# Rotary K and Q of a fused transformer kernel: one projection instead of two, and a move by DMA to the 64-row layout

**Profile.** One profiled execution on the slowest core, in us unless ns is written; L12 is line 12 of the kernel. 1 busy time (PEld: TensorE's weight loads), 2 busy tenths in 40 slices (PEclk: granted clock), 3 DMA queues, 4 the chain that ended last, 5 costly groups with the idle time before them and its releaser, 6 DMA issues.

```text
span 281.4 us, 6400 instructions; the slowest of 8 cores (278.5 to 281.4 us)
## 1 busy us (share of the span) xinstructions
PE 243.7 (87%) x2395; PEld 175.6 (62%) x2395; DVE 215.3 (77%) x467; ACT 132.4 (47%) x236; POOL 128.7 (46%) x151
## 2 busy tenths in 40 slices
PE   8794946889999999899999999598799976895894
PEld 6652722457677586475868777387556765673673
DVE  2338698989999998978998997658754887587782
ACT  3563363366767827737445655652253315031321
POOL 3134705478476762976848151253223876130121
PEclk9999779999999999999999999799999998898999
DMA  6994203980300000000000000000000000000001
GB/s 146 298 263 117 80 2 72 219 164 3 79 3 2 0 2 2 0 2 1 2 3 2 2 0 2 0 3 2 0 0 2 1 2 0 2 0 1 4 8 28
DMA packets 11384, 10.74 MB, mean 38 GB/s; under 512 B 1350, under 2 KB 10066, under 8 KB 11226
## 3 DMA queue, kind: packets, MB, share of 16 engines
q1 hardware_dynamic: 11194, 10.27, 14.8%
q10 hardware_dynamic: 160, 0.07, 0.1%
HBM read 10.03 MB, written 0.31 MB: 37 GB/s over the span
## 4 chain that ended last, share of the span: by engine, by line
PE 50%; DVE 24%; issue 9%; DVEq 6%; ACT 5%; POOL 2%; DMA 1%; POOLq 1%; ACTq 1%
PE ps_s L547 8%; PE ps_m L590 5%; PE ps_m L448 4%; PE ps_m L450 4%; PE ps_m L449 4%; DVE nmx L948 3%; PE ps_o L566 3%; PE ps_m L601 3%; DVE rcs L930 3%; PE ps_s L541 3%; PE ps_o L568 2%; PE ps_o L567 2%; PE ps_m L518 2%; PE ps_m L615 2%; PE ps_m L659 2%
## 5 line engine op out<-in xcount | busy, mean ns | idle before, releaser
L590 PE MATMUL ps_m<-blank 128*128 128x256 f16 x447 | 59.2, 282 | 16.5 <-DVE rcs L930 5.1
L590 PEld LDWEIGHTS ps_m<-blank 128*128 128x128 f16 x447 | 42.8, 101 | 29.1 <-DVE rcs L930 5.9
L346 POOL TENSOR_TENSOR p_lo<-probs 128x512 f16<-128x512 f32 x38 | 40.3, 1075 | 28.4 <-ACT probs L766 28.4
L766 ACT ACTIVATE probs<-ps_s 128x1024 f32<-128x1024 f32 x32 | 32.6, 1019 | 18.7 <-PE ps_s L547 16.9
L948 DVE TENSOR_REDUCE nmx<-ps_m 128x2 f32<-128x1024 f32 x32 | 38.6, 1217 | 2.2 <-PE ps_m L518 1.6
L547 PE MATMUL ps_s<-q,k 64*128 64x256 f32 x256 | 33.8, 384 | 0.0
L547 PEld LDWEIGHTS ps_s<-q,k 64*128 64x128 f32 x256 | 25.2, 192 | 3.2
L566 PE MATMUL ps_o<-v_hi,probs 128*128 128x65 f16 x256 | 26.6, 196 | 0.0
L567 PE MATMUL ps_o<-v_lo,probs 128*128 128x64 f16 x256 | 26.4, 194 | 0.0
L566 PEld LDWEIGHTS ps_o<-v_hi,probs 128*128 128x128 bf16 x256 | 23.6, 99 | 4.4 <-issue 3.8
L568 PE MATMUL ps_o<-v_hi,p_lo 128*128 128x65 f16 x256 | 26.3, 195 | 0.0
(11 more groups left out here) (220 smaller groups left out, 562.9 us busy)
## 6 DMA issues: line engine op xcount, KB each, us to landing
table<-modulation SPq DMA_DIRECT2D x2, 1280.0 KB, 13.1
x_all<-in_x SPq DMA_DIRECT2D x8, 256.0 KB, 9.2
probs<-in_wq SPq DMA_DIRECT2D x1, 1024.0 KB, 11.9
cossin<-in_cossin SPq DMA_DIRECT2D x1, 512.0 KB, 9.1
wo<-in_wo SPq DMA_DIRECT2D x1, 512.0 KB, 7.5
probs<-in_wkv SPq DMA_DIRECT2D x1, 384.0 KB, 6.4
rcs<-in_wmod SPq DMA_DIRECT2D x1, 384.0 KB, 11.9
f_w<-in_wd SPq DMA_DIRECT2D x2, 176.0 KB, 3.6
```

The costliest lines, as they stand in the source:

```text
L346: return engine.tensor_tensor(lo, p, p.bitcast(BF16)[:, 1:2 * L:2], ALU.subtract)
L590: nc.tensor.matmul(ps_m[:, passed % 2, 1, 0:256], blank[:, 0:128], blank[:], start=True, stop=True)
L766: nc.scalar.activation(probs[:, s0:s0 + 2, 2 * u:2 * u + 2, :].rearrange("p r k c -> p r (k c)"), ps_s[:], ACT.Exp, scale=DH0 ** -0.5).the ...
```

**Timings so far.**

| what | before |
|---|---|
| time, median of 3 (lowest to highest) | 283.92 us (282.85 to 284.51) |
| the profiled execution: time, span | 283.27 us, 281.4 us |
| TensorE busy | 243.7 us (87%), 2395 matmuls |
| VectorE busy | 215.3 us (77%) |
| ScalarE busy | 132.4 us (47%) |
| GpSimd busy | 128.7 us (46%) |
| TensorE share of the chain that ended last | 50% |
| VectorE share of that chain | 24% |

**Task.**

```python
H, KV, DH = (16, 4, 64)
def _rotate_half(t):
    t1, t2 = (t[..., :DH // 2], t[..., DH // 2:])
    return jnp.concatenate([-t2, t1], axis=-1)
q = (x @ Wq).reshape(B, L, H, DH)
k = (x @ Wk).reshape(B, L, KV, DH)
v = (x @ Wv).reshape(B, L, KV, DH)
...
q = q * cos + _rotate_half(q) * sin
k = k * cos + _rotate_half(k) * sin
attn = jnp.einsum('bqkgd,bskd->bkgqs', qg, k) * scale
attn = jax.nn.softmax(attn, axis=-1)
out = jnp.einsum('bkgqs,bskd->bqkgd', attn, v).reshape(B, L, H * DH)
return out @ Wo
```

**Patch.** K and Q are projected once, with weight columns ordered so that the first halves of all heads fill one 128-row tile and the second halves another (index i). VectorE multiplies both tiles by cosine and then both by sine, into four parts of `rcs`, which doubles in size. The steps KS and QS subtract or add one part into another in place. SyncE then moves each 32-row block by an SBUF-to-SBUF DMA to its rows in `k32` or `q32` (four DMAs for each half of a sequence's K, or of a pair's Q: 96 in all); the readers wait for these DMAs. The array `wq0` halves to 512 KB and `wkv0` falls to 256 KB. The layer-1 array `kv` now lies in `rcs`.

The order of steps is new on every engine. There are 484 blank matmuls (447 before), of which 37 stand in one place just ahead of the first B. VectorE does 15 of the 64 steps L (26 before), 8 of the 24 steps KS and QS (5 before) and 1 of the 8 steps HL (none before); GpSimd does the others.

```diff
 ORDER: PE
-        "J.0.24 CT J.1.32 HT.0 MT J.2.48 MD.0 MD.1 HT.1 K.0.0 V.0.0 J.3.4 K.0.1 Q.0.0 V.1.0 Q.0.1 HT.2 J.4.2 K.1.0 "
-        "B.0.0.0 K.1.1 J.5.2 B.0.0.1 K.2.0 HT.3 J.6.16 B.0.1.0 K.2.1 J.7.3 B.0.1.1 J.8.4 B.1.0.0 J.9.5 M.0.0 "
+        "J.0.24 CT J.1.33 MT HT.0 J.2.46 MD.0 MD.1 K.0 HT.1 J.3.9 Q.0 V.0.0 J.4.8 V.1.0 J.5.37 B.0.0.0 J.6.3 "
+        "B.0.0.1 J.7.4 K.1 HT.2 HT.3 B.0.1.0 J.8.4 B.0.1.1 K.2 J.9.4 M.0.0 C.0.0.0 WT.0.0 J.10.4 C.0.0.1 Q.1 "
...
 ORDER: SP
-        "X.4 X.5 TB X.6 X.7 FL PL FO.1.0 FO.1.1 FO.1.2 FO.1.3"
+        "X.4 X.5 KD.0.0 KD.0.1 QD.0.0 QD.0.1 TB KD.1.0 KD.1.1 X.6 KD.2.0 X.7 KD.2.1 QD.1.0 QD.1.1 KD.3.0 FL KD.3.1 "
+        "KD.4.0 KD.4.1 QD.2.0 QD.2.1 KD.5.0 KD.5.1 KD.6.0 KD.6.1 QD.3.0 QD.3.1 KD.7.0 KD.7.1 PL FO.1.0 FO.1.1 "
...
 KS, QS
-            cos_part, sin_part = (rcs[:, r % 2, s, :] for s in range(2))
-                engine.tensor_tensor(k32[:, b % NK, m, :], cos_part, sin_part, ALU.add).then_inc(signal, 1)
+            cos_part, sin_part = rcs[:, r % 2, 0, i, :], rcs[:, r % 2, 1, 1 - i, :]
+            engine.tensor_tensor(cos_part, cos_part, sin_part, ALU.subtract if i == 0 else ALU.add).then_inc(signal, 1)
...
 SyncE
+                elif kind == "KD":
+                    b, m = a
+                    r_ = rope["K", b] % 2
+                    from_below(sp, s_done, 4 * (b - NK) + 2 * m + 2)
+                    for i in range(2):
+                        wait_done(sp, "KS", b, i)
+                        for r in range(2):
+                            g = 2 * m + r
+                            sp.dma_start(k32[DH0 * r + 32 * i:DH0 * r + 32 * (i + 1), b % NK, m, :],
+                                         rcs[32 * g:32 * (g + 1), r_, 0, i, :]).then_inc(k_in[b % NK][m], 16)
...
 TensorE, K (Q alike)
-                    for s in range(2):
-                        cols = slice(m * 128, (m + 1) * 128)
-                        last = projections(banks(j)[:, s, :], (wkv_hi[:, s, cols], wkv_lo[:, s, cols]),
+                    for i in range(2):
+                        cols = slice(i * 128, (i + 1) * 128)
+                        last = projections(banks(j)[:, i, :], (wkv_hi[:, 0, cols], wkv_lo[:, 0, cols]),
                                            (hT_hi[:, b % 2, :], hT_lo[:, b % 2, :]))
...
 VectorE, K and Q
                     if r >= 2:
                         before = list(rope)[r - 2]
-                        wait_done(dve, before[0] + "S", *before[1:])
-                    if kind == "K":
-                        nc.vector.tensor_tensor(rcs[:, r % 2, :, :], banks(j), cossin[:], ALU.mult).then_inc(emptied(j), 1)
+                        for m in range(2):
+                            wait_moved(dve, before[0], before[1], m)
+                    for s in range(2):
+                        if kind == "K":
+                            product, half_rows, angle = (rcs[:, r % 2, s, :, :], banks(j),
+                                                         cossin[:, s:s + 1, :].to_broadcast([128, 2, L]))
...
+                        done = nc.vector.tensor_tensor(product, half_rows, angle, ALU.mult)
+                    done.then_inc(emptied(j), 1)
```

More of the change, by code:

```diff
@@ L59 @@
     "PE": (
[17 rows of a table removed]
[17 rows of a table added]
     ),
     "ACT": (
[12 rows of a table removed]
[12 rows of a table added]
     ),
     "DVE": (
[13 rows of a table removed]
[12 rows of a table added]
     ),
     "POOL": (
[7 rows of a table removed]
[7 rows of a table added]
     ),
     "SP": (
-        "X.4 X.5 TB X.6 X.7 FL PL FO.1.0 FO.1.1 FO.1.2 FO.1.3"
+        "X.4 X.5 KD.0.0 KD.0.1 QD.0.0 QD.0.1 TB KD.1.0 KD.1.1 X.6 KD.2.0 X.7 KD.2.1 QD.1.0 QD.1.1 KD.3.0 FL KD.3.1 "
+        "KD.4.0 KD.4.1 QD.2.0 QD.2.1 KD.5.0 KD.5.1 KD.6.0 KD.6.1 QD.3.0 QD.3.1 KD.7.0 KD.7.1 PL FO.1.0 FO.1.1 "
+        "FO.1.2 FO.1.3"
     ),
@@ L181, in program @@
         cossin = sb("cossin", [128, 2, L])
-        wq16 = sb("wq16", [D, 2, 2, H0 * DH0], FP16)
-        wq_hi, wq_lo = wq16[:, 0, :, :], wq16[:, 1, :, :]
-        wkv_hi, wkv_lo = sb("wkv_hi", [D, 3, KV0 * DH0], FP16), sb("wkv_lo", [D, 3, KV0 * DH0], FP16)
+        wq16 = sb("wq16", [D, 2, H0 * DH0], FP16)
+        wq_hi, wq_lo = wq16[:, 0, :], wq16[:, 1, :]
+        wkv_hi, wkv_lo = sb("wkv_hi", [D, 2, KV0 * DH0], FP16), sb("wkv_lo", [D, 2, KV0 * DH0], FP16)
         wo = sb("wo", [128, PAIRS, D])
@@ L205, in program @@
         hT_hi, hT_lo = sb("hT_hi", [D, 2, L], FP16), sb("hT_lo", [D, 2, L], FP16)
-        rcs = sb("rcs", [128, 2, 2, L])
+        rcs = sb("rcs", [128, 2, 2, 2, L])
         k_hi, q_hi = sb("k_hi", [128, NK, 2, L], FP16), sb("q_hi", [128, 2, 2, PAIRS, OWN], FP16)
@@ L221, in program @@
         raw = probs[:].rearrange("p a k c -> p (a k c)")
-        wq_raw = raw[:, 0:2048].rearrange("p (s n) -> p s n", s=2)
-        wkv_raw = raw[:, 2048:2816].rearrange("p (s n) -> p s n", s=3)
-        wmod = rcs[:].rearrange("p a s l -> p (a s l)")[:, 0:12 * D].rearrange("p (l n) -> p l n", l=2)
+        wq_raw = raw[:, 0:1024]
+        wkv_raw = raw[:, 2048:2560].rearrange("p (s n) -> p s n", s=2)
+        wmod = rcs[:].rearrange("p a s t l -> p (a s t l)")[:, 0:12 * D].rearrange("p (l n) -> p l n", l=2)
         raw_lo = p_lo[0:B].rearrange("p a k c -> p (a k c)").bitcast(F32)
@@ L263, in program @@
         qg = sb("qg", [128, NT, NQ])
-        kv = wq16[:].rearrange("p a s n -> p (a s n)").bitcast(F32).rearrange("p (s c) -> p s c", s=B)
+        kv = rcs[:, 0, :, :, :].rearrange("p s t l -> p (s t l)").rearrange("p (s c) -> p s c", s=B)
         sig1 = sb("sig1", [128, NT, 2, H1])
@@ L286, in program @@
         rope_hi = sem("rope_hi")
+        k_in = [[sem(f"k_in{u}_{m}") for m in range(2)] for u in range(NK)]
+        q_in = [[sem(f"q_in{u}_{m}") for m in range(2)] for u in range(2)]
         did = {(kind, e): sem(f"{kind}_{e}") for kind in ("hT_lo", "rope", "lo") for e in ("DVE", "POOL")}
@@ L340, in wait_done, with wait_moved @@
             eng.wait_ge(*place(step))
+        def wait_moved(eng, kind, a, m):
+            if kind == "K":
+                eng.wait_ge(k_in[a % NK][m], 64 * (a // NK + 1))
+            else:
+                eng.wait_ge(q_in[a % 2][m], 64 * (a // 2 + 1))
         def low_half(engine, b, i):
@@ L357, in early @@
                 return
-            r = rope[(kind[0],) + a]
-            wait_emptied(eng, (kind[0],) + a)
-            cos_part, sin_part = (rcs[:, r % 2, s, :] for s in range(2))
-            if kind == "KS":
-                b, m = a
-                from_below(eng, s_done, 4 * (b - NK) + 2 * m + 2)
-                engine.tensor_tensor(k32[:, b % NK, m, :], cos_part, sin_part, ALU.add).then_inc(signal, 1)
-            else:
-                n, i = a
-                from_below(eng, s_done, 4 * (2 * n - 3) + 2 * i + 2)
-                cos_part, sin_part = (v.rearrange("p (j b e) -> p j b e", j=4, b=2) for v in (cos_part, sin_part))
-                engine.tensor_tensor(q32[:, n % 2, :, 4 * i:4 * i + 4, :].rearrange("p b j e -> p j b e"), cos_part, sin_part,
-                                     ALU.add).then_inc(signal, 1)
+            u, i = a
+            r = rope[kind[0], u]
+            wait_emptied(eng, (kind[0], u))
+            cos_part, sin_part = rcs[:, r % 2, 0, i, :], rcs[:, r % 2, 1, 1 - i, :]
+            engine.tensor_tensor(cos_part, cos_part, sin_part, ALU.subtract if i == 0 else ALU.add).then_inc(signal, 1)
         @block.sync
@@ L419, in _ @@
                     sp.dma_start(x_all[:, b % XB, :, :], x_in[:, b, :, :]).then_inc(ld_xs[b], 16)
+                elif kind == "KD":
[8 more added lines that the diff above has]
+                                         rcs[32 * g:32 * (g + 1), r_, 0, i, :]).then_inc(k_in[b % NK][m], 16)
+                elif kind == "QD":
+                    n, m = a
+                    r_ = rope["Q", n] % 2
+                    from_below(sp, s_done, 4 * (2 * n - 3) + 2 * m + 2)
+                    for i in range(2):
+                        wait_done(sp, "QS", n, i)
+                        for r in range(2):
+                            g = 2 * m + r
+                            sp.dma_start(q32[DH0 * r + 32 * i:DH0 * r + 32 * (i + 1), n % 2, :, 4 * m:4 * m + 4, :]
+                                         .rearrange("p b j e -> p b (j e)"),
+                                         rcs[32 * g:32 * (g + 1), r_, 0, i, :].rearrange("p (b c) -> p b c", b=2)
+                                         ).then_inc(q_in[n % 2][m], 16)
                 elif kind == "TB":
@@ L484, in _ @@
                 elif kind == "K":
-                    b, m = a
+                    b = a[0]
                     wait_done(pe, "HL", b)
-                    if b == 0 and m == 0:
+                    if b == 0:
                         pe.wait_ge(w_lo_ok, 1)
-                    for s in range(2):
-                        cols = slice(m * 128, (m + 1) * 128)
-                        last = projections(banks(j)[:, s, :], (wkv_hi[:, s, cols], wkv_lo[:, s, cols]),
```

(62 more changed lines are left out.)

**After the run.** The edit saved 3.1% of the run time.

The kernel after takes 274.6 us (median of 4 runs, 273.61 to 276.08) where the kernel before, timed beside it, takes 283.38 us (4 runs, 282.62 to 284.51): a ratio of 0.9691, 95% interval 0.9628 to 0.9755. That is 8.8 us less. The predicted time was 275 us.

What follows compares the result with a forecast made beforehand. With TensorE and VectorE nearly full in layer 0's attention, VectorE was to become the limit: 5 us of its work plus some 4 of idle time, about 9 us off 283.9, gives 275 us, range 268.5 to 281.5.

Steps and rivals of the forecast that it cites:

- About 16 us leave TensorE's path: Layer 0 attention, about 28 to 188 us: removing 48 K and 96 Q matmuls takes 10.1 + 5.8 us off TensorE's path.
- TensorE's gain can't all come back, since VectorE becomes the limit: Layer 0 attention: VectorE limits the gain to about 9 us, 5 of its work and some 4 of its idle time.
- About 9 us by the end of the attention stage, nothing after: Layer 0 attention gains about 9 us; the last third, from 188 us, hardly changes.
- The start gains nothing: Smaller weights and less early TensorE work meet the 1 to 2 us taken for sequence 1's moves behind the table.
- A move takes 2.5 us and is mostly hidden: Between a sum and each reader: the added DMA takes 2.5 us, mostly hidden as K has three buffers.
- The moves of sequence 1 stand behind the table, for 1 to 2 us: These moves queue behind the table's two 1.28 MB sends, 13.1 us to landing; cost 1 to 2 us.
- The strongest way to the other side: Queue delays sequences 1 and 2's moves 10 us or more, later products wait 2.5 us each: 287 us; chance of slower 0.10.

**Why the prediction was right, and where it was not.**

The time was predicted at 275 us and measured at 274.6, 8.8 us below the kernel before. The main cause is that K and Q need about 16 us less of TensorE, in an order of steps made for it. With these matmuls put back into the new kernel it took 289.7 us, 15.1 more, and was 6.2 us slower than the old kernel timed beside it: the rest of the change alone doesn't pay. Nor does the work alone: the old kernel in its own order with the same matmuls left out took 282.5 us, 1.1 less than the old kernel beside it. The new order on the old layout took 291.8 us, and 288.3 with the matmuls left out as well.

Why the new kernel turns the work into time and the old one doesn't is shown only in part. The order of steps was made for the new layout, and each figure above contains the misfit of an order to a kernel that it wasn't made for. A new order for the old layout without the second projections wasn't tried, and it remains the open rival to the layout. The new layout also gives K and Q one turn in the two shared halves of `ps_m` in place of two. With the other half held as well, the new kernel took 313.7 us. But there the step right behind each K and Q waited for both of VectorE's products, and on the old layout it waits for one. So this shows that the new order depends on the free half, and not how much of the gain the half makes. The smaller weight loads weren't tried alone.

Point by point:

- *About 16 us leave TensorE's path.* Right for the kernel after: with the matmuls put back it lost 15.1 us. It doesn't hold for the old order, where TensorE was busy 19.69 of 20 us and still had almost nothing to give. With the matmuls left out there it was busy 12.0 us less between 28 and 188 us and waited instead, 24.7 us in 33 places against 16.8 in 17, among them 4.1 us more for the exponentials. The Trainium skill, page "TensorE: Matmul & The Clock Gate", section "Wait — 56ns, not 53.3ns?", gives 215.7 and 55.6 ns between the starts of back-to-back matmuls of 512 and 128 columns at the upper clock; the trace agrees with 0.22 and 0.06 us.
- *TensorE's gain can't all come back, since VectorE becomes the limit; 5 us of its work and 4 of its idle time make about 9 us.* The total was right, and this step failed. VectorE's busy time didn't become the limit: in 130 to 150 us it was busy 18.11 of 20 us before and 17.03 after, TensorE 19.59 and 19.40. Its idle time wasn't 7% or 11 us either. That was read from full stretches; over the whole stage, 28 to 188 us, VectorE was busy 137.4 of 160 us, 14% or 22.6 us idle, so it set no bound near 11 us. Its work fell by 9.2 us (215.3 to 206.1) and not by 5: 8.7 from the steps L (19.6 to 10.9), and 1.1 from one pass over the halved weights, against 2.8 for added sums and roundings; the rest lies in other groups. Nor is VectorE's work a term that adds: with 11 steps L (8.4 us) moved to GpSimd the old kernel took 285.7 us against 284.9 beside it, while with 11 steps given back to VectorE the new one took 287.1, 12.5 us more. In the new order added work costs time on either engine, on TensorE (15.1 us for 16) as on VectorE, though neither is always busy. This fits a chain of waits that runs through both, in a fixed order; neither engine's idle share says how much of another's work returns as time.
- *About 9 us by the end of the attention stage, nothing after.* Nearly right: the last exponential starts 6.6 us earlier (174.8 against 181.4), the first statistics of layer 1 8.9 us earlier (183.7 against 192.6), and the last 67.2 us are as long as before (67.3).
- *The start gains nothing, as the smaller weights and TensorE's lighter start only meet the cost of the moves.* Missed: the first exponential came 3.8 us earlier on the slowest cores (56.1 against 59.9). Correspondingly the way from the first to the last exponential gave only 2.8 us, and the rest of layer 0 another 2.8.
- *A move takes 2.5 us and is mostly hidden.* Right: median 2.4 us for K and 2.0 for Q. ScalarE, which reads them first, waited 4.9 us in all for K moves and 6.4 us for Q moves. The Trainium skill, page "DMA: Bandwidth & Descriptors", section "Anatomy of one DMA — SWDGE (gpsimd) path", fits a fixed 2.0 us for each DMA; that section is about another issuing path, and the 2.0 to 2.4 us here agree with it. What the prediction didn't count is SyncE's issue time, 0.59 us for each of 96, 57 us in all. It hardly matters: with one DMA of 128 rows in place of four of 32, a quarter of the issues, the kernel took 273.6 us, 1.0 less.
- *The moves of sequence 1 stand behind the table, for 1 to 2 us.* They did, at a small price: the table was issued at 41.7 us (44.3 before) and the moves of sequence 1 at 49.8 us, when their sums were ready, and the slowest K move of the kernel landed 8.5 us after its issue. The start as a whole still came out 3.8 us ahead.
- *The strongest way to the other side, queue and `rcs` buffers hold up the products.* It didn't come about: VectorE's products waited 1.6 us for moves, once.

So a right total rested partly on a wrong mechanism. The sum of 5 us of work and 4 us of idle time came out at the right size by luck: VectorE's work and its idle time were both read too small, and the runs don't add up in that way.

**What to carry to other kernels.**

Where engines run fixed orders and two are above 90% busy for long stretches, removed work can give little until the steps are placed anew (1.1 us for 16 here). The placing didn't pay in a kernel that it wasn't made for (291.8 us here): judge the change and its order as one, and ask what else the change frees, here a turn in a shared buffer. An experiment that takes such a thing away again must give the old state back and not a harsher one. A large share of the chain of waits, such as SyncE's 17%, is an invitation to test and not a price: here removing nearly all of it gave 1.0 us.

**What the runs showed of the hardware.**

A DMA from SBUF to SBUF of 32 rows took SyncE a median of 0.59 us to issue, and one of 128 rows of K 0.49 us. The one of 256 KB over 128 rows lands 2.6 us after its issue where the one of 64 KB over 32 rows takes 2.4. These are the DMA issues of the kernel with one DMA for each move (KB each, us to landing):

```profile
k<-rcs SPq DMA_DIRECT2D x16, 256.0 KB, 2.6
q<-rcs SPq DMA_DIRECT2D x8, 256.0 KB, 2.5
```

So four times the bytes came at 0.2 us more for K, and 0.5 for Q. The Trainium skill, page "DMA: Bandwidth & Descriptors", section "Rules for kernel authors", advises one transfer over 128 partitions rather than two over disjoint halves. The landing times here, of one transfer in place of four, agree with that, though the whole kernel gained only 1.0 us.

TensorE's granted clock can make a wait dearer than its length: with VectorE's 11 steps back, the 90 to 120 us stretch went from a clock of 1.00 to 0.89, and with the free bank half taken away the 60 to 90 us stretch went to 0.73, a stretch for much of which TensorE ran at 1.2 in place of 2.4 GHz. In the first of these stretches the clock fell while TensorE stood idle, in spite of the blank matmuls, whose places are fixed too. It waited 3.14 us for a maximum of VectorE, from 94.2 to 97.3 us.

```profile
97.30 0.61 PE L614 MATMUL ps_m<-blank 128*128 128x256 f16 x2 [3.14 <-DVE nmx L979]
```

In five-us stretches of the kernel with VectorE's 11 steps back, TensorE (first busy time) goes from full to 3.53 of 5 us at a clock of 1.00, then to 2.70 at 0.59, and is busy all through the next at 0.73:

```profile
85.00:90.00 5.00, 5.00 (x40) 3.04 (x36) 4.70 (x8) 4.47 (x8) 2.42 (x4) 1.00 0.01 2
90.00:95.00 5.00, 3.53 (x44) 2.17 (x42) 4.27 (x7) 3.85 (x5) 4.42 (x4) 1.00 0.11 27
95.00:100.00 5.00, 2.70 (x30) 1.86 (x31) 4.79 (x5) 0.56 (x1) 2.00 (x2) 0.59 0.35 81
100.00:105.00 5.00, 5.00 (x46) 3.69 (x46) 3.25 (x18) 1.99 (x4) 2.53 (x5) 0.73 0.00 0
```
